# The node stage's last two row passes go from VectorE to ScalarE, and beta is added before the gathers

## What was changed

- The normalisation of x3 (`x3 * deviation + shift`) and the scaling by `dinv` into `agg` are done by ScalarE for all chunks but three tiles of the last one (OWN_ROWS), which VectorE keeps. NODE_PIECES falls from 8 x 7 + 27 to 6 x 7 + 27.
- For the first five chunks ScalarE does one tile per group, from the group in which the next chunk's node work begins: the normalisation of tile j and the scaling of tile j - 1. The last two chunks follow the edge stage.
- `deviation` and `shift` have two slots and another place; the store of x3, the upper halves, the lower halves and the store of the table come some groups later.
- ScalarE's program is written out group by group from the second chunk's begin on, where it was four loops.
- GpSimd adds beta to all seven chunks before the first gather.
- The additions of edge groups to the node rows are paired up to group 165 (was 159), and the semaphore between their two halves is gone.

```diff
-PAIRED = 80
+PAIRED = 83
-        NODE_PIECES = 8 * CHUNK + 27
+        NODE_PIECES, OWN_ROWS = 6 * CHUNK + 27, 3
+        NODE_END = NODE_PIECES * NC + 2 * OWN_ROWS
...
-        upper_at = [begins[c + 1] + 8 for c in range(EARLY)]
+        kept_at = [begins[c + 1] + 14 for c in range(EARLY)]
+        upper_at = [begins[c + 1] + 12 for c in range(EARLY)]
...
             def keep_x3(c):
-                sp.wait_ge(S["node_work"], NODE_PIECES * (c + 1))
+                sp.wait_ge(S["node_rows"], rows_until(c))
+                if c == NC - 1:
+                    sp.wait_ge(S["node_work"], NODE_END - OWN_ROWS)
...
             pool.wait_ge(S["w_l_stored"], 16)
+            for c in range(NC):
+                add_beta(c)
             for n in range(P_SLOTS):
                 pool.wait_ge(S[f"p_stored{n}"], 16 * -(-(NB - n) // P_SLOTS))
...
                 gather(p_table, gathered, 2, 0, "p_gathered", "gate_added", 2, g)
-                if g % PLACES == PLACES - 1 and g // PLACES < NC:
-                    add_beta(g // PLACES)
...
+            def normed_row(c, j):
+                act.wait_ge(S["node_work"], NODE_PIECES * (c + 1))
+                rows = x3[:, CHUNK * c + j, :]
+                nc.scalar.activation(rows, rows, ACT.Identity, scale=deviation[:, c % 2, 0, j:j + 1],
+                                     bias=shift[:, c % 2, j:j + 1]).then_inc(S["node_rows"], 1)
+            def scaled_row(c, j):
+                act.wait_ge(S["node_rows"], rows_until(c) - CHUNK + j + 1)
+                t = CHUNK * c + j
+                nc.scalar.activation(agg[:, t, 0:H], x3[:, t, :], ACT.Copy, scale=dinv[:, t:t + 1]).then_inc(
+                    S["node_scaled"], 1)
...
+            def node_rows_at(g):
+                for c in range(NC - 2):
+                    j = g - begins[c + 1]
+                    if 0 <= j < CHUNK:
+                        normed_row(c, j)
+                    if 1 <= j <= CHUNK:
+                        scaled_row(c, j - 1)
-            def step(i, s):
+            def step(i, s, in_order=True):
                 at_group(copy_ea, i, s, 2)
                 at_group(round_ea, i, s, 4)
+                if in_order and isinstance(i, int):
+                    node_rows_at(2 * i + s)
                 at_group(upper_msg(0), i, s, 0)
                 at_group(upper_hidden(0), i, s, 1)
...
-                turns = [1] + [g // 2 for g in upper_at] + [R - 2]
-                for c in range(EARLY + 1):
-                    with act.Fori(turns[c], turns[c + 1]) as i:
-                        for s in range(2):
-                            step(i, s)
-                    if c < EARLY:
-                        upper_rows(c)
-                for g in range(NG - 4, NG):
+                with act.Fori(1, begins[1] // 2) as i:
+                    for s in range(2):
+                        step(i, s)
+                for g in range(begins[1], NG):
+                    if g in upper_at:
+                        upper_rows(upper_at.index(g))
                     step(g // 2, g % 2)
-                for c in range(EARLY, NC):
+                upper_rows(EARLY)
+                for c in range(EARLY + 1, NC):
+                    node_rows(c)
                     upper_rows(c)
...
-                n, j = q // L, q % L
+                n, j = q // OWN_ROWS, q % OWN_ROWS
                 rows = x3[:, L * c + j, :]
                 if n == 0:
                     worked(c, 6 * L + 26)
-                    return nc.vector.tensor_scalar(rows, rows, deviation[:, 0, j:j + 1], shift[:, j:j + 1], ALU.mult, ALU.add)
+                    return nc.vector.tensor_scalar(rows, rows, deviation[:, c % 2, 0, j:j + 1], shift[:, c % 2, j:j + 1],
+                                                   ALU.mult, ALU.add)
...
-                node_stage(NC - 1, 0, NODE_PIECES)
-                dve.wait_ge(S["node_work"], NODE_PIECES * NC)
+                node_stage(NC - 1, 0, NODE_PIECES + 2 * OWN_ROWS)
+                dve.wait_ge(S["node_work"], NODE_END)
```

More of the change, by code:

```diff
@@ L373, in gnn_kernel @@
         term = at("term", NODE_AT + 608, [P, 2, CHUNK])
-        deviation = at("deviation", NODE_AT + 672, [P, 2, CHUNK])
-        shift = at("shift", NODE_AT + 736, [P, CHUNK])
+        deviation = at("deviation", 106880, [P, 2, 2, CHUNK])
+        shift = at("shift", 106880 + 128, [P, 2, CHUNK])
         w_x = room[:, 0:KC * H2].rearrange("p (k n) -> p k n", k=KC)
@@ L384, in gnn_kernel @@
         ea_rounded ea_split ea_turned ea_ready hidden_product hidden_upper hidden_ready
-        gate_product gate_added gate_ready core_seeded core_done msg_ready msg_upper msg_split0 msg_split1 hot_ready scattered row_added agg_added
+        gate_product gate_added gate_ready core_seeded core_done msg_ready msg_upper msg_split0 msg_split1 hot_ready scattered agg_added
         slow_hot slow_scattered slow_added
-        node_work dinv_squared counts_cleared w_l_stored final_loaded
+        node_work node_rows node_scaled dinv_squared counts_cleared w_l_stored final_loaded
         slow_begun part_free
@@ L398, in gnn_kernel @@
         for k in range(2):
-            for n in ("hot_ready scattered row_added agg_added slow_hot slow_scattered slow_added multiplied dense_half "
+            for n in ("hot_ready scattered agg_added slow_hot slow_scattered slow_added multiplied dense_half "
                       "dense_added part_upper part_ready").split():
@@ L479, in adds_until, with rows_until @@
             return g
-        upper_at = [begins[c + 1] + 8 for c in range(EARLY)]
+        kept_at = [begins[c + 1] + 14 for c in range(EARLY)]
+        upper_at = [begins[c + 1] + 12 for c in range(EARLY)]
         lower_at = [g + 2 for g in upper_at]
         stored_at = [g + 10 for g in upper_at]
-        assert all(g % 2 == 0 for g in upper_at) and stored_at[-1] < NG - 4
+        assert all(g % 2 == 0 for g in upper_at) and stored_at[-1] <= NG - 4 and begins[NC - 2] + CHUNK < NG
+        def rows_until(c):
+            return CHUNK * (c + 1) - (c == NC - 1) * OWN_ROWS
         MIXED = (NM - 1) // CHUNK
@@ L584, in _ @@
                     for c in range(EARLY):
-                        if turn in (upper_at[c] // 2, stored_at[c] // 2):
+                        if turn in (kept_at[c] // 2, stored_at[c] // 2):
                             load_edges(first, turn)
                             first = turn
-                            if turn == upper_at[c] // 2:
+                            if turn == kept_at[c] // 2:
                                 keep_x3(c)
@@ L883, in scatter_anywhere @@
                                          start=u == TILES * s, stop=False, skip_group_check=True)
-                        last = nc.tensor.matmul(banks[:, 6, 0:H], hot[:, u, :], msg[:, u, :], start=False,
+                        last = nc.tensor.matmul(banks[:, 6, 0:H], hot[:, u, :], msg_lo[:, u, :].bitcast(F32), start=False,
                                                 stop=u == TILES * s + TILES - 1, skip_group_check=True)
@@ L1155, in open_gate, with node_rows @@
                     nc.scalar.activation(rows, rows, ACT.Sigmoid).then_inc(S["gate_ready"], 1)
-            def step(i, s):
+            def normed_row(c, j):
[8 more added lines that the diff above has]
+                    S["node_scaled"], 1)
+            def node_rows(c):
+                first = OWN_ROWS if c == NC - 1 else 0
+                for j in range(first, CHUNK):
+                    normed_row(c, j)
+                for j in range(first, CHUNK):
+                    scaled_row(c, j)
+            def node_rows_at(g):
+                for c in range(NC - 2):
+                    j = g - begins[c + 1]
+                    if 0 <= j < CHUNK:
+                        normed_row(c, j)
+                    if 1 <= j <= CHUNK:
+                        scaled_row(c, j - 1)
+            def step(i, s, in_order=True):
                 at_group(copy_ea, i, s, 2)
                 at_group(round_ea, i, s, 4)
+                if in_order and isinstance(i, int):
+                    node_rows_at(2 * i + s)
                 at_group(upper_msg(0), i, s, 0)
@@ L1169, in upper_rows @@
                 tiles = slice(CHUNK * c, CHUNK * (c + 1))
-                act.wait_ge(S["node_work"], NODE_PIECES * (c + 1))
+                act.wait_ge(S["node_scaled"], rows_until(c))
+                if c == NC - 1:
+                    act.wait_ge(S["node_work"], NODE_END)
                 act.wait_ge(S[f"x3_moved{c}"], 16 * (chunk_copies(c) + KEPT))
@@ L1181, in _ @@
                     step(g // 2, g % 2)
-                turns = [1] + [g // 2 for g in upper_at] + [R - 2]
-                for c in range(EARLY + 1):
-                    with act.Fori(turns[c], turns[c + 1]) as i:
-                        for s in range(2):
-                            step(i, s)
-                    if c < EARLY:
-                        upper_rows(c)
-                for g in range(NG - 4, NG):
+                with act.Fori(1, begins[1] // 2) as i:
```

(45 more changed lines are left out.)

## What the kernel has to compute

```python
# L0, per edge
ei = concat([x[src], edge_attr])
core = relu(ei @ W1 + b1) @ W2 + b2
gate = sigmoid(ei @ Wg + bg)
agg = segment_sum(gate * core, dst)
# node stage, per node row
out = agg + x
out = (out - mean(out)) * rsqrt(var(out) + EPS) * gamma + beta
x3 = layernorm(x + out)
# L1: two hops with degree norms, then logits
dinv = rsqrt(degree)
h = x3; twice: h = segment_sum(h[row] * dinv[row] * dinv[col], col)
x = layernorm(x3 + log_softmax(h @ Wl.T + bl))
```

## The kernel as it stood

| | before |
|---|---|
| time, median of 3 runs | 2717.9 us |
| profiled execution, its own time | 2723.18 us |
| its span | 2721.1 us |
| mean granted TensorE clock, share of full | 0.959 |
| busy share of the span: PE / DVE / ACT / POOL | 87% / 79% / 52% / 61% |
| ScalarE's cast of 128x256 (L1120), 500 to 1000 us, mean | 407 ns |
| VectorE's addition to a node block (L1603), 1300 to 1600 us, mean of each of its two passes | 475 and 476 ns |

### Profiler output for the unedited kernel

How to read it: one execution, slowest core, us unless ns; L and a number is a source line. 1 busy time by engine, 2 the same in 40 slices (tenths; PEclk the granted TensorE clock), 3 DMA queues, 4 the chain that set the end, 5 groups by cost and what they waited for, 6 DMA issues and landing times. The chain is left out here.

```text
span 2721.1 us, 51744 instructions
## 1 busy us (share of the span) xinstructions
PE 2377.5 (87%) x16049; PEld 1846.2 (68%) x16049; DVE 2155.7 (79%) x5245; ACT 1418.6 (52%) x2602; POOL 1663.9 (61%) x1581
## 2 busy tenths in 40 slices
PE   6879999999999998989889983789999958888874
PEld 3479999999999998988888881245545524444453
DVE  6669888888989989989899998997988943333357
ACT  1156777777777766666666652453766720000035
POOL 0067777777777766666667661455666727777720
PEclk9989999999999999999999996999999978989987
DMA  6555555555555555545555552254465676555442
GB/s 210 203 158 157 168 162 159 161 166 167 169 168 168 166 163 164 168 145 157 167 153 167 157 146 84 74 139 123 129 174 154 159 219 224 197 188 186 145 138 95
DMA packets 302012, 435.25 MB, mean 160 GB/s; under 512 B 152850, under 2 KB 223908, under 8 KB 299220
## 3 DMA queue, kind: packets, MB, share of 16 engines
q0 software_dynamic: 90368, 281.11, 35.0%
q1 hardware_dynamic: 202120, 136.24, 17.0%
q10 hardware_dynamic: 9292, 14.90, 1.6%
HBM read 361.34 MB, written 70.80 MB: 159 GB/s over the span
## 5 line engine op out<-in xcount | busy, mean ns | idle before, releaser
L679 POOL DMA_INDIRECT gathered<-p_table,src_t x784 | 806.4, 1029 | 538.6 <-DVE gate L1563 225.8
L679 POOL DMA_INDIRECT gathered<-hop_table,src_t x576 | 587.0, 1019 | 378.0 <-issue 146.7
L854 PE MATMUL banks<-w_hi,hidden_hi 128*128 128x256 f32 x1568 | 463.8, 296 | 60.0 <-DVE hidden_lo L1552 59.4
L854 PE MATMUL banks<-w_hi,hidden_lo 128*128 128x256 f32 x1568 | 446.6, 285 | 0.0
L854 PE MATMUL banks<-w_lo,hidden_hi 128*128 128x256 f32 x1568 | 446.5, 285 | 0.0
L1141 ACT CAST msg_hi<-room 128x512 fp32r<-128x512 f32 x392 | 241.8, 617 | 288.1 <-DVE room L1571 288.1
L1233 ACT CAST counts<-banks 128x686 f32 (+3 forms) x382 | 295.7, 774 | 181.7 <-PE banks L916 82.6
L854 PEld LDWEIGHTS banks<-w_hi,hidden_hi 128*128 128x128 f32 x1568 | 302.5, 193 | 74.9 <-DVE hidden_lo L1552 74.5
L1552 DVE SCALAR_TENSOR_TENSOR hidden_lo<-banks,hidden_hi 128x512 fp32r<-128x512 f32 x392 | 269.2, 689 | 94.5 <-ACT hidden_hi L1134 91.9
L916 PE MATMUL banks<-codes,low_hot 128*128 128x343 f16 (+3 forms) x958 | 240.9, 332 | 82.6 <-DVE codes L1780 65.4
L1155 ACT ACTIVATE gate<-gate 128x512 f32<-128x512 f32 x392 | 241.1, 633 | 130.1 <-DVE gate L1563 130.1
(11 more groups left out here) (217 smaller groups left out, 5352.7 us busy)
## 6 DMA issues: line engine op xcount, KB each, us to landing
counts_saved<-counts SPq DMA_DIRECT2D x20, 1568.0 KB, 9.4
ring<-counts_saved SPq DMA_DIRECT2D x20, 1568.0 KB, 7.5
ea<-in_edge_attr SPq DMA_DIRECT2D x196, 128.0 KB
gathered<-p_table,src_t POOLq DMA_INDIRECT x784
p_table<-p_t ACTq DMA_DIRECT2D x48, 256.0 KB, 4.1
hop_table<-parts SPq DMA_DIRECT2D x12, 896.0 KB
gathered<-hop_table,src_t POOLq DMA_INDIRECT x576, 2.9
x_saved<-x_room SPq DMA_DIRECT2D x7, 896.0 KB, 6.0
```

What stands on the lines that cost most here:

```text
L679: pool.indirect_dma_start(out=rows[:, n % slots, j, :], out_offset=None, in_=table[:, :], in_offset=bass.IndirectOffsetOnAxis(ap=src_t[:, ...
L854: last = nc.tensor.matmul(banks[:, 4 + half, j % 2 * H:(j % 2 + 1) * H], lhs, rhs, start=False, stop=n == len(products) - 1, skip_group_ch ...
```

## On the chip

New time over old: 0.9814, so faster.

The changed kernel takes 2667.4 us (median of 8 runs, 2661.1 to 2671.9) against 2717.0 us (8 runs, 2713.5 to 2724.3): 49.7 us less, a ratio of 0.9814 with a 95% interval of 0.9800 to 0.9829.

What follows compares the result with a forecast made beforehand. The prediction took TensorE to set the pace from 500 to 700 us and VectorE from 1500 to 1600 us. Its terms, 24 (row passes) + 2 (pairs) + 3 (tail) + 3 (beta) = 32 us, gave 2686 us, between 2664 and 2711.

Steps and rivals of the forecast that it cites:

- VectorE sets the order in the later groups, and each pass taken from it shortens a group; three quarters of 31.7 us, 24 us: Late edge stage: normalising and scaling passes of 42 tiles leave VectorE, 31.7 us, of which 24 us becomes time.
- TensorE's floor: Edge stage: TensorE's own work is near its limit, so not all of VectorE's 31.7 us turns into time.
- ScalarE has room: Edge stage: ScalarE, busy 64.30 of 100 us, can take two passes of about 0.41 us in seven or eight groups per chunk.
- The feared way to slower: Some 40 edge groups: ScalarE's row passes lengthen the engine chain by 0.8 us each; about 2740 us, slower given 0.07.
- 3 us off VectorE's serial tail: Last chunk, after the edges: four tiles go to ScalarE, taking 3 us off VectorE.
- Three more pairs, 2 us: Edge stage: three more paired additions save VectorE 2.9 us, of which 2 us is counted.
- 3.5 us for three additions, so 8 us for seven; the gathers 5 us later; net 3 us: GpSimd's beta additions moved ahead of the gathers: 8 us saved in the edge stage, first gather 5 us later, net 3.

## Looking back

### Why the prediction was right, and where it was wrong

The gain of 49.7 us has two main causes. With only the beta additions moved ahead of the gathers the kernel took 2698.3 us, 18.6 us less than the kernel before: GpSimd no longer holds up the gathers seven times. With that, three more pairs of additions and ScalarE's program written out, but the row passes still on VectorE, it took 2691.8 us; moving the row passes to ScalarE then brought 2667.4 us, 24.4 us, because VectorE sets the pace of the later groups. The remaining 6.6 us belong to the pairs and the written-out program together and are hardly clear of the spread.

The time lies in the stated range of 2664 to 2711 us, but only 3.4 us inside its lower end: the sum was 32 us where 49.7 were gained, so the width of the range covered a term that was far too small. By medians beta gave 15.6 us more than its term, pairs and written-out program 4.6 more, and the row passes with the end of the stage 2.6 less than the 24 and 3 us of their two terms. Step by step (a group is 512 edges; group times are of one profiled execution each):

- "VectorE sets the order in the later groups, and each pass taken from it shortens a group; three quarters of 31.7 us, 24 us": the mechanism was right. With the passes moved, groups 110 to 195 took 654.1 us against 675.8 us with the same kernel but the passes on VectorE. There VectorE was busy 622 of 676 us, and 28.2 us less once the passes were gone, so the 21.7 us gained are three quarters of its relief, and TensorE's waiting for VectorE's lower half of the hidden rows fell from 45.2 to 25.9 us. That 24 us came out so near is in part luck, since the 42 tiles weren't all where the sum put them. The first chunk's seven stood in groups 78 to 110, where TensorE was busy 227.3 of 229.5 us in the kernel before, and gained nothing (229.5 us before, 229.9 after), as the forecast's reason, TensorE's floor, says. The sixth chunk's seven stood behind the last group. For the 28 between them, most passes took 0.41 and 0.35 us, but some up to 1.5 us, 26.2 us in all and not the 21.1 us of the medians; the other 2 us of the relief are small pieces of the sixth chunk, which now fall behind the last group. Why a quarter of VectorE's relief in these groups became waiting wasn't looked into.
- "ScalarE has room": right as far as tried, though its two passes take 601 and 497 ns and not the 0.41 us that was taken from a cast of the same width. With both passes cut to 2 columns, which takes 0.43 of the 1.10 us per tile away, the kernel took 2665.9 us against 2667.4, no difference beyond the spread. The feared way to slower, these passes lengthening the chain while VectorE's relief only becomes waiting, didn't come: TensorE waited less for VectorE, not more. The Trainium skill, on the page "ScalarE: Activation LUTs", section "What ACT_TABLE_LOAD costs", gives about 280 ns plus 0.833 ns an element for such a pass with one operand read per partition, and some 93 ns for each further one. The trace agrees: 497 ns with one such operand (493 by the page's figures, an estimate) and 601 ns with two (586, an estimate).
- "3 us off VectorE's serial tail", for four tiles of the last chunk: the mechanism was right. From the last group to the first work of the hops (ScalarE's first copy into counts) it took 47.9 us before and 43.2 after, 4.7 us less; 2.1 us come from the four tiles, whose passes stood back to back 0.32 and 0.26 us apart, and 2.6 us from the sixth chunk's 14 passes, which had stood there too and which the forecast counted among the groups.
- "Three more pairs, 2 us": right in size, as far as four executions tell: the 18 groups around the new pairs took 144.1 and 144.2 us in two kernels with them, 146.3 and 146.7 in two without. The written-out ScalarE program, which the prediction didn't price, may have given the rest of the 6.6 us; that isn't shown.
- The step that failed is beta, "3.5 us for three additions, so 8 us for seven; the gathers 5 us later; net 3 us". It measured 18.6 us. Both halves of it were off. The price was read from matmul counts in two windows of the trace, 300 to 500 and 500 to 700 us, that differ by 27 matmuls, about half of the 56 of one group. The starts of VectorE's one-hot pass, one per group, give 26.98 and 28.04 groups in the same two windows, 1.06 groups or 7.4 us for three additions; the other engines' counts in the same windows of the kernel before said so too (VectorE 297 against 310 instructions at 11 a group, ScalarE 270 against 281 at 10). So one addition cost about 2.5 us by these windows, 2.6 over all seven, and not 1.2. And the first gather came 0.8 us later and not 5, which is within the spread: the additions began at 113 us, when the first chunk of x had landed, and GpSimd still waited 4.3 us for the table behind the last one.

What made an addition cost 2.6 us was mainly not what the trace shows most plainly. In the kernel before, a pass of VectorE that reads two tiles in SBUF (the lower half of the message) took 3.31 us instead of 0.68 at each addition. But with GpSimd kept busy in the same places for 3.88 us by memsets, which left that pass at 0.68 us, the changed kernel rose from 2667.4 to 2684.0 us: the gathers, four in a row on GpSimd at 1.25 us from start to start and two groups ahead at most, come late and TensorE waits for them. At the first place TensorE began the products of the late group at 213.36 us; in the kernel before it began them at 213.34, so there too the gathers set the moment, and the 1.20 us that TensorE had waited for the held VectorE before were not the last wait. With 2.90 us of memsets it rose to 2674.1 us. In both some 1.7 us of lateness were absorbed and the rest was paid; carried on to beta's 4.08 us this leaves at most 1 to 2 of the 18.4 us in these groups for the held pass, an estimate. The memset kernels had a shorter hold of their own (GpSimd's late pass held another pass of VectorE for 1.48 us instead of 0.43), and what a hold alone costs, without the lateness, was not tried. On the hold itself the Trainium skill says, on the page "SBUF — State Buffer", section "Who interferes with whom", that a VectorE instruction with two SBUF inputs contends with a GpSimd instruction that reads SBUF, not with one that only writes it; the trace agrees, with 3.31 us beside the addition and 0.68 us beside the memsets.

### What to carry to other kernels

An engine that issues gathers a fixed number of buffers ahead may look three quarters busy (here 152 to 156 of 200 us) and still bind for a moment: put a long operation on it either before the gathers start or beside nothing that waits for them. A pass that is visibly stretched is not yet the price; keep the resource busy without the stretch (here with writes that read nothing) and see whether the time stays. To count progress in a window, take one instruction per group and its start times, rather than the number of matmuls that fall into the window.

### What the runs showed of the hardware that was not expected

GpSimd's memsets of 128x400 take 0.43 us each and leave a two-input pass of VectorE at its usual 0.68 us. GpSimd's own two-input passes held such a pass until they were over, two in a row even (4.09 and 1.18 us gave a pass of 3.31 us), and a single one of 1.20 us made a pass of 0.43 us take 1.48. On ScalarE a pass over 2 columns still takes 0.28 us with one operand read per partition and 0.39 us with two, so that more than half of the duration of a row pass of 256 columns doesn't depend on its width (0.28 of 0.50 us, 0.39 of 0.60).
